# Layer 1 of a four-layer graph network: values as the stationary operand in 32-column bands, softmax division once per quad

**Profiler page.** The page is one execution under the profiler, slowest core; times in us unless marked ns, Lnnn a source line. Parts: engine busy times, 40 slices in busy tenths (PEclk is TensorE's granted clock), DMA queues, the critical chain, the costliest instruction groups (busy, mean ns, idle before and its releaser), DMA issues.

```text
span 1103.6 us, 18720 instructions
## 1 busy us (share of the span) xinstructions
PE 947.0 (86%) x6679; PEld 689.3 (62%) x6694; DVE 815.4 (74%) x2478; ACT 482.0 (44%) x1049; POOL 242.5 (22%) x259
## 2 busy tenths in 40 slices
PE   4887979899999999899999998999999997776443
PEld 3574747586767676676767675867676664554332
DVE  3256466667879797978889888979787977765664
ACT  3133334545354545545454546453545443433120
POOL 6011212130404031312213131304040312121010
PEclk8999989999999999999999999999999998778675
DMA  5000301212120404031222222221304030123000
GB/s 132 1 20 1 86 30 50 68 50 68 41 68 12 108 19 101 26 95 33 60 67 60 68 60 68 60 68 48 71 12 105 22 80 29 48 60 88 31 10 19
DMA packets 47074, 59.11 MB, mean 54 GB/s; under 512 B 4961, under 2 KB 43062, under 8 KB 43222
## 3 DMA queue, kind: packets, MB, share of 16 engines
q1 hardware_dynamic: 46198, 57.26, 19.4%
q0 software_dynamic: 304, 0.66, 0.4%
q10 hardware_dynamic: 480, 0.01, 0.0%
HBM read 40.74 MB, written 17.17 MB: 52 GB/s over the span
## 4 chain that ended last, share of the span: by engine, by line
PE 66%; DVE 21%; issue 7%; ACT 3%; POOL 2%; DMA 2%; SPq 0%; POOLq 0%; DVEq 0%; ACTq 0%
PE bankB L602 5%; PE bankC L613 5%; PE bankC L616 4%; PE bankD L695 4%; DVE stats L1100 3%; PE bankD L514 3%; PE bankH L514 3%; PE bankH L767 3%; PE bankF L709 2%; PE bankG L710 2%; DVE x L1119 2%; PE bankH L712 2%; DMA qst<-turn_qk 2%; PE bankB L583 1%; PE bankA L625 1%
## 5 line engine op out<-in xcount | busy, mean ns | idle before, releaser
L462 POOL TENSOR_TENSOR rstd<-ve,half 128x4 f32<-128x4 f32 x64 | 64.7, 1011 | 675.3 <-DVE ve L1114 675.3
L938 ACT ACTIVATE p<-zl,nm 128x128 f32<-128x128 f32 x256 | 81.7, 390 | 82.8 <-DVE nm L1210 82.8
L602 PE MATMUL bankB<-h,tap2T 128*128 128x256 f32 x256 | 80.1, 401 | 0.7 <-ACT ea L892 0.7
L613 PE MATMUL bankC<-wihraw,w2T 128*128 128x256 f32 x288 | 79.9, 389 | 0.0
L695 PE MATMUL bankD<-h1x,p1T 128*128 128x33 f32 x512 | 66.9, 276 | 5.5 <-ACT p1T L945 4.1
L695 PEld LDWEIGHTS bankD<-h1x,p1T 128*128 128x128 f32 x512 | 63.1, 194 | 11.8 <-ACT p1T L945 10.5
L1204 DVE TENSOR_TENSOR zi<-bankD,e 128x512 f32<-128x512 f32 x64 | 44.0, 687 | 31.9 <-PE bankD L683 30.8
L616 PE MATMUL bankC<-wihraw,w2T 128*128 128x256 f32 x256 | 67.0, 385 | 0.0
L945 ACT ACTIVATE p1T<-bankD 128x512 f32<-128x512 f32 x64 | 38.2, 597 | 46.6 <-PE bankD L514 46.6
L1279 DVE RECIPROCAL w2raw<-w2raw 128x256 f32<-128x256 f32 x32 | 56.1, 1753 | 1.1
L1230 DVE TENSOR_REDUCE nm<-bankF 128x4 f32<-128x512 f32 x64 | 44.1, 689 | 16.9 <-PE bankF L733 16.4
(11 more groups left out here) (292 smaller groups left out, 2489.3 us busy)
## 6 DMA issues: line engine op xcount, KB each, us to landing
turn_qk<-pieces SPq DMA_DIRECT2D x32, 384.0 KB, 3.0
kst<-turn_qk SPq DMA_DIRECT2D x32, 384.0 KB
qst<-turn_qk SPq DMA_DIRECT2D x32, 384.0 KB
x<-in_x SPq DMA_DIRECT2D x16, 256.0 KB, 3.9
adj<-in_adj SPq DMA_DIRECT2D x16, 256.0 KB, 4.2
out<-res SPq DMA_DIRECT2D x16, 256.0 KB, 2.3
kst<-turn_qk SPq DMA_DIRECT2D x16, 128.0 KB
qst<-turn_qk SPq DMA_DIRECT2D x16, 128.0 KB
```

What stands on the lines that cost most here:

```text
L462: g_.tensor_tensor(rstd[i][:, :], ve[i][:, :], half[:, :], ALU.pow).then_inc(rstd_r[i], 1)
L602: last = mm(both, weights, h1[:, 1, :, j:j + HALF], start=j == 0, stop=j == PAIRS)
L613: last = mm(even, w2T[:, 2 * k, :], hd[:, 0, :, k:k + HALF], start=k == 0, stop=k == PAIRS)
L938: last = a_(p1[:, h, :], zl[:, h, :], ACT.Exp, bias=nm1[:, h:h + 1])
```

**Starting point.**

- median of 3 runs: 1103.46 us
- profiled execution, its span: 1105.66 us, 1103.6 us
- TensorE busy: 947.0 us (86%)
- VectorE busy: 815.4 us (74%)
- ScalarE busy: 482.0 us (44%)
- mean granted TensorE clock: 0.933 of full
- layer-1 products (L695), busy: 66.9 us
- exponentials (L938), busy, one: 81.7 us, 390 ns
- copy of the transposed weights (L945), one: 597 ns

**Reference program.**

```python
h = jnp.einsum('bni,io->bno', x, W).reshape(x.shape[0], x.shape[1], H, D)
h = h.transpose(0, 2, 1, 3)
...
e = e_i[:, :, :, None] + e_j[:, :, None, :]
e = jnp.where(e > 0, e, LRELU_SLOPE * e)
e = jnp.where(adj[:, None, :, :] > 0, e, NEG_INF)
attn = jax.nn.softmax(e, axis=-1)
out = jnp.einsum('bhnm,bhmd->bhnd', attn, h)
out = out.transpose(0, 2, 1, 3).reshape(x.shape[0], x.shape[1], H * D)
...
x = _layernorm(x + _L1_gnn_ref(x, adj, L1_gnn_W, L1_gnn_a), axis=-1)
```

**Patch.** The values become the stationary operand, 32 columns per head, each head writing its own band of 32 partitions of bank D; the result is features by nodes. ScalarE copies it to SBUF for each graph, and four transposes per quad turn it back. The row sums come from the accumulator output of the exponential instruction. The division and the residual addition are done once for a quad, in 128x512 passes. The column of ones is gone. All engines' lists are in a new order.

```diff
-                    pe.wait_ge(S["o1_r"], nth(q, QUAD, g))
+                    pe.wait_ge(S["u1s_r"], nth(q, QUAD, g))
...
             def l1_output(q, g):
                 pe.wait_ge(S["p1T_r"], nth(q, QUAD, g + 1))
                 for h in range(H1):
-                    last = mm(bD[:, h, 0:D1 + 1], p1T[:, h, :], h1x[:, g, h, :], start=True, stop=True)
+                    last = mm(bD[D1 * h:D1 * h + D1, 0, :], h1x[:, g, h, :], p1T[:, h, :], start=True, stop=True)
                 last.then_inc(S["u1_ps"], 1)
+
+            def l1_output_back(q):
+                pe.wait_ge(S["u1s_r"], nth(q, QUAD, QUAD))
+                transposes(bD, o1s).then_inc(S["u1n_ps"], 1)
...
+                if g == 0 and later(q):
+                    act.wait_ge(S["rc1_r"], nth(q, 1, 0))
                 for h in range(H1):
-                    last = a_(p1[:, h, :], zl[:, h, :], ACT.Exp, bias=nm1[:, h:h + 1])
+                    last = a_(p1[:, h, :], zl[:, h, :], ACT.Exp, bias=nm1[:, h:h + 1], accum_out=den1[:, g, h:h + 1])
...
+            def l1_output(q, g):
+                act.wait_ge(S["u1_ps"], nth(q, QUAD, g + 1))
+                if g == 0 and later(q):
+                    act.wait_ge(S["u1n_ps"], nth(q, 1, 0))
+                a_(o1s[:, g, :], bD[:, 0, :], ACT.Copy).then_inc(S["u1s_r"], 1)
...
-            def l1_output(q, g):
-                dve.wait_ge(S["u1_ps"], nth(q, QUAD, g + 1))
-                v.reciprocal(rc1[:, :], bD[:, :, D1]).then_inc(S["rc1_r"], 1)
-                dve.wait_ge(S["rc1_r"], nth(q, QUAD, g + 1))
-                v.tensor_tensor(o1[:, :, :], bD[:, :, 0:D1], rc1[:, :].unsqueeze(2).to_broadcast([128, H1, D1]), ALU.mult).then_inc(S["o1_r"], 1)
-                dve.wait_ge(S["o1_r"], nth(q, QUAD, g + 1))
-                v.tensor_tensor(y1[:, g, :], o1[:, :, :].rearrange("p h e -> p (h e)"), x1[:, g, :], ALU.add).then_inc(S["y1_r"], 1)
+            def l1_output_back(q):
+                dve.wait_ge(S["p1_r"], nth(q, QUAD, QUAD))
+                v.reciprocal(rc1[:, :, :], den1[:, :, :]).then_inc(S["rc1_r"], 1)
+                dve.wait_ge(S["u1n_ps"], nth(q, 1, 1))
+                dve.wait_ge(S["rc1_r"], nth(q, 1, 1))
+                v.tensor_tensor(o1[:, :, :].rearrange("p g (h e) -> p g h e", h=H1), bD[:, :, :].rearrange("p g (h e) -> p g h e", h=H1),
+                                rc1[:, :, :].unsqueeze(3).to_broadcast([128, QUAD, H1, D1]), ALU.mult).then_inc(S["o1_r"], 1)
+                dve.wait_ge(S["o1_r"], nth(q, 1, 1))
+                v.tensor_tensor(y1[:, :, :], o1[:, :, :], x1[:, :, :], ALU.add).then_inc(S["y1_r"], 1)
```

More of the change, by code:

```diff
@@ L65 @@
     "PE": [
[19 rows of a table removed]
[19 rows of a table added]
     ],
     "DVE": [
[9 rows of a table removed]
[9 rows of a table added]
     ],
     "Activation": [
[10 rows of a table removed]
[11 rows of a table added]
     ],
     "Pool": [
-        ("l1_norm", 2), ("l2_transposes", 2), ("l0_close", 1), ("l3_values", 5), ("l2_norm", 4), ("l0_messages", 0),
-        ("l0_distances", 0), ("l2_parts", 2), ("l2_round", 2), ("l3_norm", 5),
+        ("l0_close", 1), ("l3_values", 5), ("l1_norm", 2), ("l2_transposes", 2), ("l0_messages", 0),
+        ("l0_distances", 0), ("l2_norm", 4), ("l2_parts", 2), ("l2_round", 2), ("l3_norm", 5),
     ],
     "SP": [
-        ("l2_parts", 5), ("l0_transposes", 2), ("l2_fetch", 5), ("l2_rows", 5), ("l3_close", 8),
+        ("l2_fetch", 5), ("l3_close", 8), ("l2_rows", 5), ("l0_transposes", 1), ("l2_parts", 4),
     ],
@@ L228, in build @@
         ejT = sb("ejT", [128, QUAD, 128], BF16)
-        h1x = sb("h1x", [128, QUAD, H1, D1 + 1])
+        h1x = sb("h1x", [128, QUAD, H1, D1])
+        o1s = sb("o1s", [128, QUAD, 128])
+        den1 = sb("den1", [128, QUAD, H1])
         zi = sb("zi", [128, H1, 128])
@@ L234, in build @@
         p1T = sb("p1T", [128, H1, 128])
-        rc1 = sb("rc1", [128, H1])
-        o1 = sb("o1", [128, H1, D1])
+        rc1 = sb("rc1", [128, QUAD, H1])
+        o1 = sb("o1", [128, QUAD, 128])
         y1 = sb("y1", [128, QUAD, 128])
@@ L284, in build @@
             y0T_ps x1_r x1T_ps x1T_r e1_ps e1_r ejs_r ej3_r ejT_ps ejT_r h1n_ps h1x_r z1_ps zi_r zl_r
-            nm1_r p1_r p1T_ps p1T_r u1_ps rc1_r o1_r y1_r
+            nm1_r p1_r p1T_ps p1T_r u1_ps u1s_r u1n_ps rc1_r o1_r y1_r
             x2_r x2c_r x2d_r x2T_ps x2T_r q_ps qf_r k_ps kf_r v_ps v_r v2_r part0_r rest_r part1_r part2_r
@@ L295, in build @@
         rstd_r = [sem(f"rstd{i}_r") for i in range(LAYERS)]
-        POOL_C = 22
+        POOL_C = 21
         EARLY_C = 9
@@ L442, in _ @@
             const(g_.memset(half[:, :], -0.5))
-            const(g_.memset(h1x[:, :, :, D1:D1 + 1], 1.0))
             const(g_.memset(v2x[:, :, :, D2:STRIP], 0.0))
@@ L649, in l1_transposes @@
                 if later(q):
-                    pe.wait_ge(S["o1_r"], nth(q, QUAD, 0))
+                    pe.wait_ge(S["o1_r"], nth(q, 1, 0))
                 transposes(bD, x1).then_inc(S["x1T_ps"], 1)
@@ L833, in _ @@
                          l1_scores=l1_scores, l1_values=l1_values, l1_rows=l1_rows, l1_logits=l1_logits, l1_turn=l1_turn,
-                         l1_output=l1_output, l2_transposes=l2_transposes, l2_project=l2_project, l2_maximum=l2_maximum,
+                         l1_output=l1_output, l1_output_back=l1_output_back, l2_transposes=l2_transposes, l2_project=l2_project, l2_maximum=l2_maximum,
                          l2_rows=l2_rows, l2_weights=l2_weights, l2_output=l2_output, l2_output_back=l2_output_back, l2_output_turn=l2_output_turn,
@@ L925, in l1_h @@
                 act.wait_ge(S["h1n_ps"], nth(q, 1, 1))
-                a_(h1x[:, :, :, 0:D1], bD[:, :, :].rearrange("p g (h e) -> p g h e", h=H1), ACT.Copy).then_inc(S["h1x_r"], 1)
+                a_(h1x[:, :, :, :], bD[:, :, :].rearrange("p g (h e) -> p g h e", h=H1), ACT.Copy).then_inc(S["h1x_r"], 1)
             def l1_rows(q):
@@ L1029, in _ @@
                           l0_gate_z=l0_z, l0_update=l0_n, l1_transposes=l1_x, l1_values=l1_h, l1_rows=l1_rows,
-                          l1_exp=l1_exp, l1_turn=l1_turned, l2_transposes=l2_x, l2_project=l2_k, l2_v=l2_v, l2_fetch=l2_fetch,
+                          l1_exp=l1_exp, l1_turn=l1_turned, l1_output=l1_output, l2_transposes=l2_x, l2_project=l2_k, l2_v=l2_v, l2_fetch=l2_fetch,
                           l2_parts=l2_parts, l2_round=l2_round, l2_rows=l2_rows, l2_weights=l2_weights, l2_output_back=l2_output_back, l2_output_turn=l2_output_turned,
@@ L1309, in l3_close, with l0_apply @@
                 norm_apply(3, q, res, y3, S["res_r"])
+            def l0_apply(q):
+                if later(q):
+                    dve.wait_ge(S["y1_r"], nth(q, 1, 0))
+                norm_apply(0, q, x1, bC, S["x1_r"])
             def l1_norm(q):
-                dve.wait_ge(S["y1_r"], nth(q, QUAD, QUAD))
+                dve.wait_ge(S["y1_r"], nth(q, 1, 1))
                 norm_stats(1, q, y1)
@@ L1327, in _ @@
                 l2_project=l2_q, l3_transposes=lambda q: (norm_apply(2, q, x3, y2, S["x3_r"]), l3_masks(q)),
-                l0_mix=l0_mix, l0_apply=lambda q: norm_apply(0, q, x1, bC, S["x1_r"]),
+                l0_mix=l0_mix, l0_apply=l0_apply,
                 l3_scores=l3_scores, l2_maximum=l2_maximum, l1_scores=l1_scores, l3_values=l3_values,
-                l1_logits=l1_logits, l1_output=l1_output, l2_rows=l2_rows, l3_weights=l3_att, l3_output=l3_output,
+                l1_logits=l1_logits, l1_output_back=l1_output_back, l2_rows=l2_rows, l3_weights=l3_att, l3_output=l3_output,
                 l3_norm=l3_norm, l3_close=l3_close, l0_gate_r=l0_xc, l0_gate_z=l0_r1, l0_u=l0_u, l0_update=l0_y))
```

**Effect.** Run time went down by 2.5%.

The changed kernel takes 1072.96 us (median of 4 runs, 1072.52 to 1077.76) against 1102.09 us before (4 runs, 1098.1 to 1105.18). The ratio is 0.9748 with a 95% interval of 0.9704 to 0.9791: about 29 us less.

What follows compares the result with a forecast made beforehand. The prediction took TensorE's work to set the pace: 37 us off its products, less 7 to 10 us for added transposes, about 28 us net, giving 1077 us, range 1061 to 1093 us.

Steps and rivals of the forecast that it cites:

- The banded products and the transposes take about 28 us off TensorE.: Layer 1's head products on TensorE: bands remove 37 us over 64 graphs, added transposes cost 7 to 10 us.
- TensorE's work sets the pace, and what leaves it should leave the time.: In a typical step of 58.60 us TensorE is busy 55.62 us, so time it saves should shorten the kernel.
- VectorE loses 48 us against 25: VectorE loses reciprocal, multiply and addition per graph, 48 us, and gains two 128x512 passes and a small reciprocal per quad, 25.
- ScalarE can bear both.: ScalarE, half its time free, can take 64 copies of about 0.25 us and the accumulator's readout behind 256 exponentials.
- Head and tail gain little.: At the kernel's start and end, where the clock is low and TensorE waits, little time is gained.
- The way to end slower: Accumulation nearly doubles each exponential; bank D's serial chain sets the pace, ending near 1112 us; chance of slower 0.06.

**Why the prediction was right in its number, and where its reasoning missed.**

The forecast was 1077 us, 1061 to 1093; the kernel took 1072.96 us. Main cause of the gain: the banded products take 0.51 us per graph off TensorE, and the division per quad takes VectorE's small instructions per graph away and lets a ScalarE copy free bank D. Work on either engine passes into the length of a step, the period at which the pipeline takes up a quad: at full clock 55.9 us now, 58.4 us before. In the new lists the parts add up. The new lists with the code of before cost 9 us (1116.0 us against 1106.21 us for the kernel before, timed beside it). With the division per quad, the ScalarE copies, the transposes and the accumulator, but the old products, the kernel took 1096.82 us, 19 us less. The bands then gave 18 us by the ratios to the kernel before, 24 us by the medians. The code alone did not pay either: in the lists of before the changed code took 1115.4 us, against 1106.5 us for the kernel before beside it.

That the number came so close was in part luck. The forecast had one term, 28 us off TensorE at its full price. The bands gave 18 to 24 us, the rest of the code 19 us that had no term, and the lists took 9 us back.

- "The banded products and the transposes take about 28 us off TensorE." Nearly right in size. Eight banded matmuls hold the engine 0.36 us, not 0.29, as half of a group of sixteen suggested; 0.51 us for 64 graphs less 16 times 0.43 us is 26 us. The Trainium skill, "TensorEngine Tiling (Array Packing)", under Key Properties, says that different tiles can load weights and multiply in parallel; the trace agrees, with 0.36 us instead of 0.87, and stays under the "Theoretical Speedup" of up to 4 that the same page gives for a dimension of 32: it is 2.4 here.
- "TensorE's work sets the pace, and what leaves it should leave the time." This step failed as a rule. TensorE was busy for 95% of a step, yet in the old lists the changed code made it idle for 4.4 us a step instead of 3.0, and the kernel got slower. When 2.04 us a step went back onto TensorE in the new lists, with the old products put back alone, 1.1 came out. What was missing is that the results TensorE waits for must come earlier as well: in the old lists it stood 1.45 us a step in front of layer 2's division on VectorE, 0.19 us before.
- "VectorE loses 48 us against 25" stood in the text but had no term in the sum. Measured, VectorE's busy time fell by 17.8 us (815.4 to 797.6), not 23; one reason is that layer 1's pass that writes zl takes 785 ns instead of 722. With 2.9 us a step of work on constants added to VectorE's list the step grew by 2.9 us and the kernel took 1121.8 us; so VectorE's time has a price, in these lists a higher one than TensorE's. Its 74% busy share hid this: it is an average over the whole run, and in a steady step VectorE is busy for 49.2 of 55.9 us, 88%.
- "ScalarE can bear both." Half right. Without the accumulator output the kernel took 1065.5 us, 7 to 13 us less, though ScalarE is busy for 48% of the run only. The readout is an instruction of its own of 188 ns, and four exponentials take 1.65 us instead of 1.28. That this delays the products behind them, rather than other work of ScalarE, is a reading and was not tested.
- The order had no term. Alone it cost about 9 us: the steady step was 58.6 us against 58.4, and what follows layer 0's last copy x0T took 255.8 us instead of 247.3. With the changed code the same lists bring the step from 59.0 to 55.9 us.
- "Head and tail gain little." Right for the two together. The filling of the pipeline is 11 us shorter and what follows the last layer-1 copy x1T is 10 us longer, because the new lists place that copy differently; counted from layer 0's copy x0T the end is 247.3 us before and 248.4 us after.
- The way to end slower, a serial chain through bank D made longer by the accumulation, did not come about: the accumulation costs 7 to 13 us in the new order, 9 to 11 us in the old.

What stays open: the places of the moved pieces in the mixed kernels were chosen by hand, and moving four copies alone was worth 9 us. A better mixture might do better, so "neither part pays alone" is shown for these lists, not for all. The 19 us of the division per quad are not separated into VectorE's lighter work and the earlier release of bank D; VectorE's busy time fell by 0.9 us of the 1.5 us by which the step became shorter.

**What to carry to other kernels.**

When two engines wait for each other, price a change on both, and don't trust a busy share taken over the whole run: add a known amount of work to one engine and read the length of a steady step at full clock. A mean over all steps mixes in the filling of the pipeline and the dips of the clock, and a mark whose place in the lists moved shifts time between the beginning and the end. Code and instruction order are one design here; test a part in an order made for it. Here a row sum from the accumulator cost an instruction for each exponential, and a freed engine gained nothing where what it waits for next did not come earlier too.

**What the runs showed of the hardware.**

- A VectorE pass with two SBUF inputs that takes 0.29 us took 0.84 and 1.13 us where a GpSimd pass ran. Both ended 0.15 us behind the end of a GpSimd pass (two passes of about 1.2 us lie in 410.47 to 412.79 us; VectorE's ended at 411.77 and 412.94). The Trainium skill, "SBUF — State Buffer", under "SBUF: two separate sides", calls the port pair that the two engines share "an exclusive lock, not a bandwidth split"; the trace agrees with a wait for the whole pass. Work placed on VectorE has thus a price that depends on its place: 2.13 or 0.75 us for the same three instructions.
- The exponential's accumulator output appears as a second instruction of 188 ns behind each exponential. Partly overlapped, it makes each of them take about 0.41 us instead of 0.32 (a quarter of 1.65 and of 1.28 us).
- Eight banded matmuls of 32 columns hold TensorE 0.36 us and sixteen 0.57 us. So eight more cost 0.21 us, and an estimate from the two is a part of 0.15 us that comes once per group. In the changed kernel a banded group also starts later behind its predecessor: 0.32 us behind the start of a group of four bf16 matmuls (392.78 to 393.10 us), where a full-width group follows after 0.22 us (394.19 to 394.41).
